# Sixteen instead of fourteen copies per slot on ScalarE in a decoder kernel on eight Trainium2 cores

## The chip, the cores and the metric

The kernel runs on the 8 cores of one Trainium2 chip (two dies of four cores). The cores exchange nothing; each one computes one of eight sequences. The metric is the device time of the slowest core in microseconds (us), the median of several executions. Engines are written as in the profile: PE is TensorE, ACT is ScalarE, DVE is VectorE, POOL is GpSimd, SP is SyncE, which starts the DMAs. PEld is the loading of PE's weights.

## The reference

Two decoder layers on x of 8 x 256 x 128 (sequences, tokens, features), float32, cut to what matters here:

```
x = x + rnn(layernorm(x))                       # gated recurrence over tokens, 256 states
x = x + cross_attention(layernorm(x), ctx, dist)  # 16 heads of width 8, bias -log(dist)
x = x + moe(layernorm(x))                       # 8 experts, top 2, capacity over all 8 sequences
x = x + linear_attention(layernorm(x))
x = x + mlstm(layernorm(x), ctx)
x = x + moe2(layernorm(x))                      # 8 experts, top 2, no capacity

# cross_attention, for each sequence and head:
scores = q @ k.T - log(dist + 1e-9) * |scale|   # 256 x 256
out    = softmax(scores) @ v
```

The capacity of the first mixture of experts counts the choices of all eight sequences. So every core computes the recurrence, the cross attention and the choice of experts for all eight sequences, and the rest for its own one only.

## The kernel before

Each engine has an instruction stream of its own, written out in full, and engines meet only at semaphores. A stream is put together from several lanes (`rnn`, `proj`, `attention`, `outcome`, `first_moe` and others). Each lane yields a number for the place of its next piece, and the pieces are merged in the order of these numbers. After that the order of a stream is fixed, and an instruction that waits holds up all that stand behind it on its engine.

The bulk of the program are eight **slots**, one for each sequence (slot 0 is the core's own), of 16 **units** each, numbered 0 to 127 through all slots. A unit is two heads of one half of the queries. It goes through these steps:

- PE computes the scores of a unit (L1037, two matmuls), two units ahead, into one of two score banks.
- DVE adds the distance bias to the scores and takes each row's minimum (L1572, two instructions and two that read the accumulator).
- ACT takes the exponential (L787, two instructions), into a ring of four buffers `prob`.
- PE transposes the probabilities (L1056, four transposes), two units behind, into bank 5 for even and bank 6 for odd units. Before it does so it waits until the copy of the unit two before has left that bank.
- The transposed probabilities are **copied** out of the bank into a ring of five buffers `pT`, three units behind (`COPY_LAG`). ACT does this copy at L774 or DVE at L1555.
- PE weighs the values with the copies of two units at once (L1078, 16 matmuls).

Which engine copies is set by `ACT_COPIES`: the units of a slot, counted from 0, whose copy ACT does. DVE does the others. PE waits at the semaphore of the engine that copied:

```
def copied_by_act(unit):
    return unit % UNITS in ACT_COPIES
...
if unit >= COPY_LAG and copied_by_act(unit - COPY_LAG):
    turned_copy(unit - COPY_LAG)
```

The last two lines stand in ACT's attention lane directly behind the exponentials of a unit; DVE's lane has the same two with `not copied_by_act`, about a unit behind its bias instructions.

In between, the other lanes place work for later slots. The recurrence of a coming sequence is spread over slots 0 to 5: PE's gate products (L924), ACT's tanh of the three gates (L711, two instructions each; the last pair of a sequence is the candidate gate), DVE's L1413 on the candidate gate (two instructions, which wait for the second tanh of that pair), L1508 and two scans (L1513), and PE's output product L933, which waits for the scans. Once per slot ACT also copies the weighed values of the slot before (`value`, L803), and PE multiplies them at L1111. The first mixture of experts of the own sequence is spread over slots 2 to 7: PE L1160, ACT L823, DVE L1703, PE L1141, ACT copy L828.

Of the kernel before, what the change touches and what calls it, by code (L numbers as in the profile page):

```python
# [58 lines left out]

TURN_LAG, COPY_LAG, WEIGH_LAG = 2, 3, 4  # L60

ACT_COPIES = (2, 3, 4, 5, 6, 7, 8, 9, 10, 11, 12, 13, 14, 15)


HV = HD + 1
# [21 lines left out]
def copied_by_act(unit):  # L87
    return unit % UNITS in ACT_COPIES

# [27 lines left out]
def decoder(nc, a, out):  # L117
    with ExitStack() as ctx:
# [3 lines left out]
        def sig(name, per):  # L122
            return Signal(nc, ctx, name, per)
# [213 lines left out]
        p_turned = sig("p_turned", UNITS)  # L337
        pT_dve = sig("pT_dve", UNITS - len(ACT_COPIES))
        pT_act = sig("pT_act", len(ACT_COPIES))
        pv_done = sig("pv_done", QUADS)  # L340
# [1616 lines left out]
```

How the kernel before makes its waits and increments, by code:

```python
        @block.sync  # L463
# [1 line left out]
            def load_x(k):  # L465
                if k >= 2:
                    sp.wait_ge(xn_ready[1].sem, xn_ready[1].at(k - 2, 1))
                if k == 2:
                    sp.wait_ge(x_kept.sem, 1)
                sp.dma_start(x_in[:, k % 2], a["x"][k]).then_inc(x_loaded[k % 2].sem, 16)
# [1 line left out]
            def load_ctx(k):  # L473
                if k >= 2:
                    sp.wait_ge(kv_psum.sem, kv_psum.at(k - 2, 1))
                sp.dma_start(ctxT_f[:, k % 2], a["ctxT"][k]).then_inc(ctxf_loaded[k % 2].sem, 16)
# [12 lines left out]
            def bounce_qk(k):  # L489
                sp.wait_ge(parts_ready.sem, k)
                if k == 1:
                    sp.wait_ge(first_qr[0], 32 * PARTS)
                    sp.wait_ge(first_qr[1], 16 * PARTS)
                else:
                    sp.wait_ge(qr_in.sem, qr_in.at(k - 2, qr_in.per))
                sp.dma_start(bounce_q.rearrange("a p t -> p a t"), qk_p[:, 0]).then_inc(bounced.sem, 16)
                k_to_dram(bounced.sem)
                sp.wait_ge(bounced.sem, bounced.at(k - 1, 48))
                if k >= 2:
                    sp.wait_ge(s_psum.sem, s_psum.at(k - 2, UNITS))
                spread(qr, bounce_q, 0, k % 2, qr_in.sem)
                spread(kr, bounce_k, 1, k % 2, qr_in.sem)
# [17 lines left out]
            setup_load(sp, att_pack[:], a["att_pack"], weights_in)  # L521
            load_ctx(1)
            sp.wait_ge(rnn_y.sem, 1)
            load_dist(1)
            sp.wait_ge(k_cut, PARTS)
            k_to_dram(k_out)
```

## Time and profile before

| | |
|---|---|
| time, median of 3 runs | 346.3 us (345.19 to 346.8) |
| the profiled execution | 348.29 us |
| its span on the slowest core (core 4) | 346.6 us |
| spans of the other cores | 341.2 to 344.0 us |
| busy on core 4: PE, PEld | 311.4 us (90%), 250.9 us (72%) |
| ACT, DVE, POOL | 244.4 us (71%), 233.9 us (68%), 69.6 us (20%) |
| slots 0 to 7, from the first score product of a slot to that of the next | 36 to 264 us |

The busy times are shares of the whole span. A share says little about a stage: in the slots three engines are close to full at once, so what a change is worth there is read from who waits for whom in one slot. An instruction's time as it is shown reaches to the end of its write; on ACT and DVE the next instruction starts before that, so a string of instructions takes less than the sum of their times.

### The profile page before, as it was taken

The page shows a single profiled execution, that of the slowest core. Times are in us where ns is not written, and L with a number is a line of the kernel's source. Part 1 is how long each engine was busy: PE and PEld are TensorE (multiplying, and loading weights), DVE is VectorE, ACT ScalarE, POOL GpSimd, SP SyncE. Part 2 cuts the span into 40 slices and gives each one's busy share as a digit, 9 for nine tenths or more (in the row PEclk, how much of TensorE's full clock was granted, in tenths as well). Part 3 has the DMA queues.
Part 4 walks back from the last instruction along what each step waited for, and adds up shares of the span by engine and source line. Part 5 has one row for each costly group of instructions (what it writes and reads, how often), then busy time and mean ns, then how long its engine had stood idle before and what let it go on. Part 6 is the DMA issues. An engine that isn't in the chain of part 4 may idle for free.

```text
span 346.6 us, 8399 instructions; the slowest of 8 cores (341.2 to 346.6 us)
## 1 busy us (share of the span) xinstructions
PE 311.4 (90%) x2821; PEld 250.9 (72%) x2821; DVE 233.9 (68%) x973; ACT 244.4 (71%) x560; POOL 69.6 (20%) x95
## 2 busy tenths in 40 slices
PE   2884986799999999999999999999998898988996
PEld 1673764577677777787787787778876686777996
DVE  3463675638998987989996988776672685554212
ACT  1774485779999989989989988998893250405451
POOL 5141141214224114115026014000000040130000
PEclk9998798879999999999999999999999999999999
DMA  6456116953923813912502602684040000000000
GB/s 188 150 175 151 26 39 140 208 178 73 223 59 113 209 33 84 223 48 61 139 3 61 140 2 62 144 237 124 2 122 3 0 0 0 2 0 2 2 2 15
DMA packets 26679, 29.83 MB, mean 86 GB/s; under 512 B 2876, under 2 KB 21700, under 8 KB 25428
## 3 DMA queue, kind: packets, MB, share of 16 engines
q1 hardware_dynamic: 26636, 29.29, 33.4%
q8 instruction: 23, 0.38, 0.5%
q14 instruction: 20, 0.16, 0.2%
HBM read 24.95 MB, written 4.33 MB: 84 GB/s over the span
## 4 chain that ended last, share of the span: by engine, by line
PE 60%; DVE 12%; DMA 9%; issue 8%; ACT 7%; SPq 2%; POOL 1%; DVEq 0%; POOLq 0%; ACTq 0%
PE bank L1056 12%; PE bank L1141 8%; PE bank L1078 7%; PE bank L1037 5%; PE bank L924 5%; PE bank L1327 4%; ACT prob L787 4%; DMA kr<-bounce_k 3%; PE bank L1160 3%; DMA bounce_k<-qk_p 2%; PE bank L911 2%; DVE mix L1572 2%; PE bank L916 2%; PE bank L933 2%; DVE mix L1413 1%
## 5 line engine op out<-in xcount | busy, mean ns | idle before, releaser
L787 ACT ACTIVATE prob<-mix,mneg 128x256 f32<-128x256 f32 x256 | 120.4, 510 | 15.2 <-DVE mneg L1572 15.1
L1572 DVE CUSTOM_DVE_ANT_0 mix<-bank,nb 128x256 f32<-128x256 f32 x256 | 97.2, 418 | 25.5 <-PE bank L1037 20.8
L1056 PE MATMUL bank<-rnn_pack,prob 128*128 128x128 f32 x512 | 82.6, 285 | 0.1
L774 ACT COPY pT<-bank 128x512 f32<-128x512 f32 x112 | 65.0, 580 | 9.9 <-PE bank L1056 9.4
L1056 PEld LDWEIGHTS bank<-rnn_pack,prob 128*128 128x128 f32 x512 | 58.8, 144 | 15.3 <-issue 12.4
L1037 PE MATMUL bank<-kr,qr 72*128 72x256 bf16 x256 | 50.6, 280 | 3.4 <-DMA kr<-bounce_k 2.5
L1078 PE MATMUL bank<-pT,v_pad 128*32 128x128 f32 x1024 | 42.1, 283 | 3.1 <-ACT pT L774 2.9
L1078 PEld LDWEIGHTS bank<-pT,v_pad 128*32 128x32 f32 x1024 | 24.7, 110 | 19.0 <-issue 11.4
L1037 PEld LDWEIGHTS bank<-kr,qr 72*128 72x128 bf16 x256 | 24.9, 101 | 10.6 <-DMA kr<-bounce_k 2.8
L1141 PE MATMUL bank<-w_down,hid 128*128 128x128 f32 x256 | 31.2, 276 | 0.0
L911 PE MATMUL bank<-idle_zeros 128*128 128x256 f32 x120 | 29.9, 398 | 1.0 <-ACT y_exp L834 1.0
L1141 PEld LDWEIGHTS bank<-w_down,hid 128*128 128x128 f32 x256 | 30.2, 192 | 0.5
L924 PE MATMUL bank<-n_rnn_xnT,rnn_pack 128*128 128x256 f32 x96 | 29.4, 418 | 1.1 <-ACT n_rnn_xnT L703 1.1
L911 PEld LDWEIGHTS bank<-idle_zeros 128*128 128x128 f32 x120 | 22.8, 197 | 4.6 <-ACT y_exp L834 1.1
L711 ACT ACTIVATE mix<-bank,b_rnn_half 128x256 f32<-128x256 f32 x48 | 20.8, 474 | 5.2 <-PE bank L924 5.1
L893 ACT ACTIVATE hid<-bank,later_pack 128x256 f32<-128x256 f32 x32 | 13.1, 476 | 11.9 <-PE bank L1327 11.7
L1572 DVE DVE_READ_ACCUMULATOR2_ANT mneg<- 128x1 f32 x256 | 21.2, 83 | 0.0
L924 PEld LDWEIGHTS bank<-n_rnn_xnT,rnn_pack 128*128 128x128 f32 x96 | 17.6, 211 | 3.4 <-ACT n_rnn_xnT L703 1.7
L631 POOL TENSOR_TENSOR mix<-mix,qk_p 128x512 f32<-128x512 f32 x7 | 8.1, 1163 | 54.9 <-DVE qk_p L1545 54.9
L933 PE MATMUL bank<-wd_rnn,mix 128*128 128x128 f32 x64 | 10.0, 304 | 10.0 <-DVE mix L1513 9.7
L1850 DVE SCALAR_TENSOR_TENSOR x_e<-bank,gate,x_e 128x128 f32<-128x128 f32 x16 | 4.9, 347 | 20.2 <-PE bank L1141 20.2
L703 ACT COPY n_rnn_xnT<-bank 128x256 f32<-128x256 f32 x10 | 3.8, 378 | 18.9 <-PE bank L916 18.9
(269 smaller groups left out, 451.1 us busy)
## 6 DMA issues: line engine op xcount, KB each, us to landing
kr<-bounce_k SPq DMA_DIRECT2D x24, 192.0 KB
w_up<-in_w_up SPq DMA_DIRECT2D x8, 512.0 KB, 8.6
w_down<-in_w_down SPq DMA_DIRECT2D x8, 512.0 KB, 10.6
qr<-bounce_q SPq DMA_DIRECT2D x21, 192.0 KB
nb<-in_dist SPq DMA_DIRECT2D x8, 256.0 KB, 5.5
bounce_k<-qk_p SPq DMA_DIRECT2D x8, 192.0 KB, 2.5
bounce_q<-qk_p SPq DMA_DIRECT2D x7, 192.0 KB, 2.1
later_pack<-in_later_pack SPq DMA_DIRECT2D x1, 1028.5 KB
```

Source lines behind the costliest of these rows:

```text
L711: ins = nc.scalar.activation(dst[:, e], gate_bank(k, g)[:, e * S:(e + 1) * S], ACT.Tanh, bias=b_rnn_half[:, g * EH + e:g * EH + e + 1], sc ...
L774: nc.scalar.copy(pT[:, unit % PT_RING], bank[TURN + unit % 2][:]).then_inc(pT_act.sem, 1)
L787: last = nc.scalar.activation(prob[:, unit % PROB_RING, j], sc[:, unit % SC_RING, j], ACT.Exp, scale=-1.0, bias=mneg[:, k % 2, col:col + 1])
L911: nc.tensor.matmul(bank[idle][:, 0:S], idle_zeros[:, 0:P], idle_zeros[:], start=True, stop=True)
L924: ins = nc.tensor.matmul(gate_bank(k, g)[:, half(e)], w_rnn[:, c * P:(c + 1) * P], n_rnn.xnT[:], start=True, stop=True)
L933: last = nc.tensor.matmul(bank[RNN][:, tok(n)], hT[:, e, tok(n)], wd_rnn[:, e], start=(e == 0), stop=(e == EH - 1))
L1037: last = nc.tensor.matmul(bank[SCORE + unit % 2][:, half(j)], qr[:, k % 2, h, tok(qt)], kr[:, k % 2, h, :], start=True, stop=True)
L1056: last = nc.tensor.transpose(bank[TURN + unit % 2][:, tok(NT * j + kt)], prob[:, unit % PROB_RING, j, tok(kt)], ident[:])
L1078: last = nc.tensor.matmul(bank[VALUE][g * GROUP:(g + 1) * GROUP, to:to + P], window, pT[:, unit % PT_RING, tok(NT * j + kt)], start=first, ...
L1141: last = nc.tensor.matmul(to[:, tok(n)], hid[:, e % HID_RING, c, tok(n)], w_down[:, e, c], start=(c == 0), stop=(c == FC - 1))
L1327: last = nc.tensor.matmul(bank[2 * (e % 2) + c2][:, half(c)], w_up[:, e, f:f + P], n_moe.xnT[:], start=True, stop=True)
L1572: last = nc.vector.tensor_tensor_reduce(sc[:, unit % SC_RING, j], bank[SCORE + unit % 2][:, j * S:(j + 1) * S], nb[:, k, qt], 1.0, BIG, AL ...
```

## The change

`ACT_COPIES` now holds all sixteen units of a slot. The diff:

```diff
-ACT_COPIES = (2, 3, 4, 5, 6, 7, 8, 9, 10, 11, 12, 13, 14, 15)
+ACT_COPIES = tuple(range(16))
```

The copies of units 0 and 1 of each slot, 16 in all, go from DVE's stream into ACT's. The streams of PE, POOL and SP keep their order; PE waits for ACT's semaphore `pT_act` where it waited for `pT_dve`.

ACT's stream in slot 5, before, from the exponential of unit 83 (unit 3 of the slot) on; `prob` rows are exponentials, the two `pT` rows with bank5 and bank6 copies of an even and an odd unit, `mix` rows tanh:

```order
L787 ACTIVATE prob<-mix,mneg 128x256
L711 ACTIVATE mix<-bank0,b_rnn_half 128x256
L803 COPY value<-bank7 128x512
L711 ACTIVATE mix<-bank0,b_rnn_half 128x256
L787 ACTIVATE prob<-mix,mneg 128x256 x5
L774 COPY pT<-bank5 128x512
L711 ACTIVATE mix<-bank0,b_rnn_half 128x256 x2
L787 ACTIVATE prob<-mix,mneg 128x256 x2
```

The same place of ACT's stream in the changed kernel:

```order
L787 ACTIVATE prob<-mix,mneg 128x256
L711 ACTIVATE mix<-bank0,b_rnn_half 128x256
L803 COPY value<-bank7 128x512
L711 ACTIVATE mix<-bank0,b_rnn_half 128x256
L787 ACTIVATE prob<-mix,mneg 128x256
L774 COPY pT<-bank5 128x512
L787 ACTIVATE prob<-mix,mneg 128x256 x2
L774 COPY pT<-bank6 128x512
L787 ACTIVATE prob<-mix,mneg 128x256 x2
L774 COPY pT<-bank5 128x512
L711 ACTIVATE mix<-bank0,b_rnn_half 128x256 x2
L787 ACTIVATE prob<-mix,mneg 128x256 x2
```

The string of five exponentials (the second of unit 83, two of 84, two of 85) is cut by the copies of units 80 and 81, and the tanh pair of the candidate gate (the `x2` row of L711) now stands behind both. It reads alike in slots 1 to 4, and in slot 6 without the tanh rows.

DVE's stream at the same place of slot 5, before (ISA rows are the bias instruction and the reading of its accumulator):

```order
L1548 CAST qk_p<-mix 128x2x256
L1555 COPY pT<-bank 128x512
L1572 ISA mix,mneg<-bank,nb 128x256
L1572 ISA mneg 128x1
L1572 ISA mix,mneg<-bank,nb 128x256
L1572 ISA mneg 128x1
L1555 COPY pT<-bank 128x512
```

And in the changed kernel:

```order
L1548 CAST qk_p<-mix 128x2x256
L1572 ISA mix,mneg<-bank,nb 128x256
L1572 ISA mneg 128x1
L1572 ISA mix,mneg<-bank,nb 128x256
L1572 ISA mneg 128x1
```

Both copies have left; what follows on DVE, up to L1413 and the scans, keeps its order.

ACT's stream in slot 7, before, from the value copy on (`hid` is the tanh of an expert):

```order
L803 COPY value<-bank7 128x512
L787 ACTIVATE prob<-mix,mneg 128x256 x3
L823 ACTIVATE hid<-bank0 128x512
L787 ACTIVATE prob<-mix,mneg 128x256 x2
L774 COPY pT<-bank5 128x512
```

And in the changed kernel:

```order
L803 COPY value<-bank7 128x512
L787 ACTIVATE prob<-mix,mneg 128x256
L774 COPY pT<-bank5 128x512
L787 ACTIVATE prob<-mix,mneg 128x256 x2
L774 COPY pT<-bank6 128x512
L823 ACTIVATE hid<-bank0 128x512
L787 ACTIVATE prob<-mix,mneg 128x256 x2
L774 COPY pT<-bank5 128x512
```

Here the two copies stand ahead of the tanh of an expert.

## Rows read from the trace of the kernel before

**Rows 1.** Busy time in slots 5, 6, 7: start:end, length, PE, PEld, DVE, ACT, POOL.
```profile
179.05:206.35 27.30, 27.04 (x295) 21.62 (x293) 23.06 (x98) 25.49 (x60) 6.62 (x8) 1.00 0.26 65
206.35:230.84 24.49, 23.37 (x271) 18.33 (x269) 17.52 (x81) 22.95 (x53) 4.06 (x4) 1.00 0.56 137
230.84:264.00 33.16, 31.60 (x370) 25.36 (x368) 20.38 (x88) 27.78 (x62) 0.43 (x2) 1.00 0.27 80
```

**Rows 2.** Groups by line: busy us, mean ns of one, idle before and its end.
```profile
L774 ACT COPY pT<-bank 128x512 f32<-128x512 f32 x112 | 65.0, 580 | 9.9 <-PE bank L1056 9.4
L1555 DVE COPY pT<-bank 128x512 f32<-128x512 f32 x16 | 11.1, 691 | 7.7 <-PE bank L1056 7.6
```

**Rows 3.** ACT's timeline in slot 5: start us, us, count at the end.
```profile
188.15 0.59 ACT L803 COPY value<-bank 128x512 f32<-128x512 f32 x1 [0.35 <-PE bank L1078]
188.64 0.48 ACT L711 ACTIVATE mix<-bank,b_rnn_half 128x256 f32<-128x256 f32 x1
189.00 2.10 ACT L787 ACTIVATE prob<-mix,mneg 128x256 f32<-128x256 f32 x5
191.00 0.57 ACT L774 COPY pT<-bank 128x512 f32<-128x512 f32 x1
191.47 0.84 ACT L711 ACTIVATE mix<-bank,b_rnn_half 128x256 f32<-128x256 f32 x2
...
196.94 0.91 ACT L787 ACTIVATE prob<-mix,mneg 128x256 f32<-128x256 f32 x2 [0.32 <-DVE mneg L1572]
```

**Rows 4.** PE's timeline in slot 5.
```profile
189.71 0.64 PE L1056 MATMUL bank<-rnn_pack,prob 128*128 128x128 f32 x4
...
192.43 0.38 PE L1037 MATMUL bank<-kr,qr 72*128 72x256 bf16 x2
...
196.39 1.13 PE L933 MATMUL bank<-wd_rnn,mix 128*128 128x128 f32 x8 [0.23 <-DVE mix L1513]
```

**Rows 5.** DVE's timeline in slot 5.
```profile
192.24 0.08 DVE L1572 DVE_READ_ACCUMULATOR2_ANT mneg<- 128x1 f32 x1
192.35 0.48 DVE L1413 SCALAR_TENSOR_TENSOR mix<-bank,b_rnn_twice,mix 128x256 f32<-128x256 f32 x1
193.03 0.42 DVE L1572 CUSTOM_DVE_ANT_0 mix<-bank,nb 128x256 f32<-128x256 f32 x1 [0.20 <-PE bank L1037]
...
194.97 1.27 DVE L1513 TENSOR_TENSOR_SCAN mix<-mix 128x256 f32<-128x256 f32 x2
```

**Rows 6.** Timeline of ACT and DVE in slot 2.
```profile
109.06 0.84 ACT L711 ACTIVATE mix<-bank,b_rnn_half 128x256 f32<-128x256 f32 x2
...
110.52 0.48 DVE L1413 SCALAR_TENSOR_TENSOR mix<-bank,b_rnn_twice,mix 128x256 f32<-128x256 f32 x1
...
110.91 0.41 DVE L1572 CUSTOM_DVE_ANT_0 mix<-bank,nb 128x256 f32<-128x256 f32 x1
```

**Rows 7.** PE's timeline in slot 6.
```profile
215.74 0.63 PE L1056 MATMUL bank<-rnn_pack,prob 128*128 128x128 f32 x4
...
216.52 0.65 PE L1078 MATMUL bank<-pT,v_pad 128*32 128x128 f32 x16
...
222.01 0.64 PE L1078 MATMUL bank<-pT,v_pad 128*32 128x128 f32 x16 [0.47 <-ACT pT L774]
```

**Rows 8.** ACT's timeline in slot 6.
```profile
214.67 1.31 ACT L787 ACTIVATE prob<-mix,mneg 128x256 f32<-128x256 f32 x3
216.16 0.91 ACT L787 ACTIVATE prob<-mix,mneg 128x256 f32<-128x256 f32 x2 [0.19 <-DVE mneg L1572]
...
221.28 0.59 ACT L774 COPY pT<-bank 128x512 f32<-128x512 f32 x1
```

**Rows 9.** ACT's timeline in slot 7.
```profile
246.41 0.37 ACT L828 COPY y_exp<-bank 128x256 f32<-128x256 f32 x1 [0.79 <-PE bank L1141]
```

**Rows 10.** PE's waits in slots 0 and 2: us in total, times, longest.
```profile
PE bank L1037 <- DMA kr<-bounce_k: 2.5, 1, 2.5
PE bank L933 <- DVE mix L1513: 0.5, 1, 0.5
```

## The prediction

> **What bounds the kernel now.** I read the busy time by slot first. In slot 5, 27.30 us long, PE is busy 27.04 us, ACT 25.49 and DVE 23.06 [rows 1]; slots 3 and 4 read the same within 0.3 us on PE and ACT. So PE sets the pace there, with ACT close behind. The copies come next: ACT's take 580 ns, DVE's 691 ns, and before both groups the engine's idle time ended with PE's transposes [rows 2]. No PE instruction is shown as waiting for a copy of DVE. In the waits of PE, the only wait inside slots 3, 4 and 5 is one of 0.2 us at L933 for DVE's scan, and slot 2 has the same one with 0.5 us [rows 4, 10]. Then I followed that wait back through the timelines of slot 5. L933 starts at 196.39, after the two scans, which start at 194.97. Ahead of them on DVE stand L1508, the second L1413, the bias of unit 88 at 193.03 and the first L1413 at 192.35. The bias was ended by PE: its scores lie at 192.43 + 0.38 [rows 4, 5]. The first L1413 starts where two things end within 0.01 us of each other: the reading of the accumulator ahead of it on DVE (192.32), and ACT's tanh pair (191.47 + 0.84 = 192.31), for which it waits at a semaphore [rows 3, 5]. The reader is to see that tie: whatever moves the tanh pair moves L1413.
>
> **What the change removes.** 16 copies of 691 ns leave DVE, two per slot, 1.4 us of a slot's 23 us. In slot 5 the DVE instructions between the copies and the first L1413 are released by PE's scores or by ACT, not by DVE's queue, so I book no gain for it; the bound on that is the third rival.
>
> **What it adds to ACT in a slot.** Two steps are taken from the string in slot 5 [rows 3]: five exponentials from 189.00 to 191.00, so 0.40 us from one start to the next, and 0.47 us from the copy's start to the next one's. With the copies put in, the second exponential of unit 83 still starts at 189.00, since the work ahead of it hangs on PE. Copy 80 starts at 189.40 and ends at 189.97. The exponentials of 84 follow at 189.87 and 190.27, copy 81 at 190.67, those of 85 at 191.14 and 191.54, copy 82 at 191.94 in place of 191.00: a lag of 0.94 us.
>
> The price could also be the copy's whole length, 0.58 us, if the next instruction could not start before its end. Then the lag is 1.16 us. The rows show the overlap in the same place and on the same tiles, so I take 0.47.
>
> The Trainium skill ("VectorE: DVE Perf Modes", the section on the TRN2 errata) gives a ScalarE operation from PSUM to SBUF 172 cycles plus one per element at 1.2 GHz, an estimate of 570 ns for 512 elements: near the row's length, not its step. By it as a step the lag is 1.14 us, which the upper price above covers.
>
> **Where the lag meets PE in slots 1, 3, 4 and 5.** First at the transposes of unit 82, which need bank 5 empty. They stood at 189.71. From the end of a copy to PE's start I take 0.14 us, from the one place where PE plainly waits for a copy: 221.28 + 0.59 to 222.01 [rows 7, 8]. So they start at 189.97 + 0.14 = 190.11, 0.40 us late.
>
> Second, and this decides, at the tanh pair. It starts 0.94 us later and ends at 193.25, so the first L1413 starts at 193.29. The bias of unit 88 stands behind it in DVE's queue and follows 0.39 us after (110.52 to 110.91 in slot 2, where nothing lies between) [rows 6]. That is 193.68 in place of 193.03, **0.65 us** late. By PE's scores alone, 0.40 us late, it would be 0.40. All that follows to L933 hangs on DVE: L1413, L1508, the scans. So L933 starts at 197.04, 0.65 us later, and the 0.40 us from above are contained in it. Behind L933 PE is full to the end of the slot, and nothing gives this back. ACT does recover: before the exponentials at 196.94 it waited 0.32 us for DVE, and DVE is now 0.65 late while ACT is 0.94 late; the difference of 0.29 fits into that wait [rows 3]. The next slot thus starts as this one did. Slots 1, 3 and 4 have the same rows at the same distances within 0.1 us. Four slots: 2.6 us.
>
> **Slot 2.** Here the gates of the own route hold DVE up, and the tanh pair (end 109.90) is 0.62 us ahead of L1413 at 110.52 [rows 6]. Late by 0.94 it ends at 110.84, L1413 starts at 110.88: **0.36 us**.
>
> **Slot 6.** It has no recurrence. Copy 96 goes behind the first exponential of the three at 214.67: 215.07 to 215.64. The transposes of 98 move from 215.74 to 215.78. Copy 97 starts at 216.34 (two exponentials more) and ends at 216.91. PE's weighing of units 96 and 97 moves from 216.52 to 217.05, 0.53 us. ACT's next exponential moves from 216.16 to 216.81, since the 0.19 us wait for DVE and a little more go. From there to the copy at 221.28 ACT has no gap, and PE waits for that copy [rows 7, 8]. So **0.65 us** stand at 222.01, contained in which are the 0.53.
>
> **Slots 0 and 7.** In slot 0 ACT has room, and slot 1 starts when PE has waited 2.5 us for the DMA of `kr` [rows 10]; POOL and SP, which lead up to that DMA, keep their order. In slot 7 the lag reaches the tanh of an expert, but ACT then waits 0.79 us for PE at the copy at 246.41 [rows 9], so it has little to carry on, and what PE takes from it in between keeps some room. I book nothing for either slot; if that room were not there, slot 7 would cost up to the lag, 0.94 us.
>
> **Sum.** 2.6 + 0.36 + 0.65 = 3.6 us. The profiled execution of 348.29 us becomes 351.9. It lies 2.0 us above the median of the runs; on the median of 346.3 the same sum gives **349.9 us**, 1.0% more. The ends: with a step of 0.58 us the four slots give 0.87 each, slot 2 0.58 and slot 6 0.87, together 4.9 us (351.2). If L1413 did not hang on the tanh pair, only the stalls at the copies would be left: 0.40 less the 0.23 us that PE waits at L933 anyway, in four slots 0.7, nothing in slot 2, 0.5 in slot 6, together 1.2 us (347.5).
>
> **The rivals.** *ACT becomes the bound.* If the lag were never won back, each of slots 1 to 7 would add 0.94 us: 6.6 us, 352.9. For it speaks that ACT is already busy 25.49 of 27.30 us; against it that 26.4 still leaves 0.9 us, and the wait at 196.94. It decides from the point on where ACT's waits in a slot sum to less than 0.94.
>
> *Nothing changes.* PE stays the fullest engine with 27.04 us against 26.4 for ACT, the rings of four and five buffers carry the lag, and the time stays at 346.3, give or take 0.7. For it speaks that PE hardly waits for a copy in slots 3 to 5. Against it speaks the tie at L1413, which no ring covers. It decides if the tanh pair has over 0.3 us of room. The Trainium skill ("Perfetto Trace Analysis", "Identifying the Most-Contended Engine") says that improvements come from the engine with the highest occupancy; read strictly, that is this rival. The Trainium skill, same page, under "Optimizing Scalar/DVE Operations", would move work to Scalar where DVE is saturated. The rows show the reverse order here: ACT is the fuller of the two in all three slots.
>
> *DVE's relief pays* (not slower). If the copies on DVE are what makes the scans late, L933's waits vanish: 0.5 in slot 2 and 0.2 to 0.3 in slots 1, 3, 4, 5, together 1.4 us, 344.9. For it speaks that both copies stand ahead of L1413 in the queue; against it, that the bias of unit 88 was ended by PE. It decides if L1413 can start before 192.3 in slot 5, for which the tanh pair would have to be earlier.
>
> **How the numbers follow.** My forecast gets 0.64, ACT as the bound 0.10, no change 0.18, DVE's relief 0.08. About 0.5%, or 1.7 us, is what a measurement of this kernel tells from no change. Slower by more: the first two, less the lower edge of the forecast, 0.70. Within: no change, that edge and most of the relief, 0.26. Faster: 0.04, if the relief also shortens slot 0. The likeliest case's own range is 347.5 to 351.2. The range for 8 in 10 reaches from 346.6, into the case of no change, to 352.9, where ACT is the bound.
>
> **What would show it.** In the changed profile: no L1555; L774 128 times at about 580 ns; in slots 1 and 3 to 5 the first L1413 on DVE idle before it for some 0.6 us until ACT's tanh, and PE's waits at L933 of about 0.5 us (0.23 + 0.65 less 0.40); a wait of about 0.4 us before the transposes of unit 2 of a slot; slots 3 to 5 each 0.65 us longer; DVE 11 us less busy. The forecast is wrong if the copies cost ACT another step than 0.47, if the tanh pair is released by something later than copy 82, or if ACT's lag passes into the next slot.

## The result, and the profile after

The changed kernel takes 351.39 us (median of 4 runs, 350.57 to 352.11) against 346.55 us of the kernel before, run beside it (345.19 to 348.66): a ratio of 1.013, 95% interval 1.0095 to 1.0166. The profiled run took 350.57 us, with a span of 348.8 us on core 6. The forecast was 349.9 us: the median lies 1.5 us above it and just outside the likeliest case's own range of 347.5 to 351.2, but within the range for 8 in 10.

Spans hide the place of a loss, since slot 0 and what follows slot 7 differ by up to 3.2 us from core to core. So I read the start of every slot from its first score matmul, and the end of slot 7 from the start of ACT's copy of its values (L803). From slot 2 on the lengths agree on all eight cores within 0.05 us where the granted clock is 1.00. (1.00 is 2.4 GHz. Core 4 before has 28.60 us in slot 1, at a mean granted clock of 0.89, so a part of it at the lower level; core 0, at 1.00, has 25.58. With that core 4 was the slowest by 2.6 us, and the profiled run of before is no measure of the median.) In us:

| slot | 1 | 2 | 3 | 4 | 5 | 6 | 7 | sum 2 to 7 |
|---|---|---|---|---|---|---|---|---|
| before | 25.6 to 26.0 | 28.32 | 27.30 | 27.53 | 27.30 | 24.48 | 33.20 | 168.1 |
| after | 26.1 to 26.8 | 28.70 | 27.97 | 28.35 | 27.97 | 25.15 | 33.07 | 171.2 |
| longer, core by core | 0.2 to 1.2 | 0.38 | 0.67 | 0.82 | 0.67 | 0.67 | -0.13 | 3.1 |
| forecast | 0.65 | 0.36 | 0.65 | 0.65 | 0.65 | 0.65 | 0 | 3.0 |

Busy time by slot after, on core 6 as all rows of this section (slots 5, 6, 7; columns as in [rows 1]):

```profile
176.35:204.32 27.97, 27.23 (x295) 21.66 (x292) 21.94 (x96) 26.44 (x62) 6.62 (x8) 1.00 0.24 63
204.32:229.47 25.15, 23.51 (x271) 18.42 (x269) 16.91 (x79) 23.79 (x55) 4.05 (x4) 1.00 0.57 149
229.47:262.55 33.08, 31.52 (x371) 25.40 (x369) 19.16 (x85) 28.55 (x65) 0.43 (x2) 1.00 0.22 68
```

ACT gained 0.95 us in slot 5 and DVE lost 1.12. The work of PE is the same (295 matmuls in slot 5) and the slot is 0.67 us longer, so look for waits. The group of copies, which answers to [rows 2], L1555 being gone:

```profile
L774 ACT COPY pT<-bank 128x512 f32<-128x512 f32 x128 | 75.2, 588 | 4.9 <-PE bank L1056 4.4
```

ACT's timeline in slot 5, the place of [rows 3]:

```profile
185.45 0.58 ACT L803 COPY value<-bank 128x512 f32<-128x512 f32 x1 [0.35 <-PE bank L1078]
...
186.70 0.58 ACT L774 COPY pT<-bank 128x512 f32<-128x512 f32 x1
187.17 0.92 ACT L787 ACTIVATE prob<-mix,mneg 128x256 f32<-128x256 f32 x2
187.98 0.59 ACT L774 COPY pT<-bank 128x512 f32<-128x512 f32 x1
188.44 0.92 ACT L787 ACTIVATE prob<-mix,mneg 128x256 f32<-128x256 f32 x2
189.25 0.59 ACT L774 COPY pT<-bank 128x512 f32<-128x512 f32 x1
189.72 0.86 ACT L711 ACTIVATE mix<-bank,b_rnn_half 128x256 f32<-128x256 f32 x2
```

From 186.70 to 187.17 and from 187.98 to 188.44 a copy takes 0.47 us of ACT's string, though it is shown with 0.58. Counted from the slot's start (176.35 here, 179.05 before), the copy of unit 82 starts at 12.90 in place of 11.95. PE in the same slot, as in [rows 4]:

```profile
186.09 1.08 PE L1111 MATMUL bank<-spot_wowr,value 128*128 128x108 f32 x8
187.43 0.63 PE L1056 MATMUL bank<-rnn_pack,prob 128*128 128x128 f32 x4 [0.26 <-ACT pT L774]
...
194.36 1.13 PE L933 MATMUL bank<-wd_rnn,mix 128*128 128x128 f32 x8 [0.45 <-DVE mix L1513]
```

And DVE, as in [rows 5]:

```profile
190.61 0.48 DVE L1413 SCALAR_TENSOR_TENSOR mix<-bank,b_rnn_twice,mix 128x256 f32<-128x256 f32 x1 [0.57 <-ACT mix L711]
191.02 0.41 DVE L1572 CUSTOM_DVE_ANT_0 mix<-bank,nb 128x256 f32<-128x256 f32 x1
...
192.94 1.27 DVE L1513 TENSOR_TENSOR_SCAN mix<-mix 128x256 f32<-128x256 f32 x2
```

The tie of before is broken: L1413 stands idle for 0.57 us and ACT's tanh is named. From the slot's start, the transposes of unit 82 are 0.42 us later than before, L1413 0.96, the bias of unit 88 0.69, L933 0.67. The wait ahead of the transposes is shown with 0.26 only: L1111 ahead of them is shown with 1.08 us in both traces, but before, the transposes started 0.92 us after it (188.79 to 189.71). So 0.16 us of the delay lie under the time shown for L1111, and the wait as shown is smaller than the delay. Slot 6 on PE, the two weighings of [rows 7]:

```profile
215.05 0.65 PE L1078 MATMUL bank<-pT,v_pad 128*32 128x128 f32 x16 [0.43 <-ACT pT L774]
...
220.65 0.64 PE L1078 MATMUL bank<-pT,v_pad 128*32 128x128 f32 x16 [0.56 <-ACT pT L774]
```

They are 0.56 and 0.67 us later in the slot; 0.53 and 0.65 were forecast.

Slot 1 is not like slot 5. L1413 waits 0.57 us for the tanh there too (core 6), but PE pays earlier, at a weighing, and has no wait at L933; before, 0.30 to 0.33 us stood at L933 there and none at the weighing. On all eight cores this wait is 0.58 to 0.60 us:

```profile
80.54 0.64 PE L1078 MATMUL bank<-pT,v_pad 128*32 128x128 f32 x16 [0.58 <-ACT pT L774]
```

In slot 7 the 0.79 us that ACT waited before L828 [rows 9] are gone; the 0.71 before the next L823, for PE, stood there before as well:

```profile
244.92 0.37 ACT L828 COPY y_exp<-bank 128x256 f32<-128x256 f32 x1
246.01 0.60 ACT L823 ACTIVATE hid<-bank 128x512 f32<-128x512 f32 x1 [0.71 <-PE bank L1160]
```

### The profile page after: what moved, and what is told of

Its sections match the earlier page's. It is cut to its first block, busy times and chain, and to the rows that moved or that the text cites. A ratio compares the mean times of both kernels' runs of the same rounds, so it can differ in the third digit from the quotient of the medians.

```text
span 348.8 us, 8399 instructions; the slowest of 8 cores (345.4 to 348.8 us)
## 1 busy us (share of the span) xinstructions
PE 311.7 (89%) x2821; PEld 250.9 (72%) x2821; DVE 225.7 (65%) x957; ACT 251.2 (72%) x576; POOL 69.6 (20%) x95
## 4 chain that ended last, share of the span: by engine, by line
PE 58%; DVE 12%; ACT 11%; issue 9%; DMA 4%; POOL 2%; SPq 1%; DVEq 0%; POOLq 0%; ACTq 0%
PE bank L1056 11%; PE bank L1141 8%; PE bank L1078 8%; ACT prob L787 6%; PE bank L1037 5%; PE bank L1327 5%; PE bank L924 4%; PE bank L1160 3%; ACT pT L774 3%; PE bank L911 2%; PE bank L933 2%; DMA bounce_k<-qk_p 2%; PE bank L916 2%; DVE mix L1572 2%; ACT mix L711 1%
## 5 line engine op out<-in xcount | busy, mean ns | idle before, releaser
L787 ACT ACTIVATE prob<-mix,mneg 128x256 f32<-128x256 f32 x256 | 123.1, 520 | 12.2 <-DVE mneg L1572 11.9
L1056 PE MATMUL bank<-rnn_pack,prob 128*128 128x128 f32 x512 | 80.8, 280 | 1.3 <-ACT pT L774 1.3
L774 ACT COPY pT<-bank 128x512 f32<-128x512 f32 x128 | 75.2, 588 | 4.9 <-PE bank L1056 4.4
L1056 PEld LDWEIGHTS bank<-rnn_pack,prob 128*128 128x128 f32 x512 | 56.2, 140 | 17.1 <-issue 13.9
L1037 PE MATMUL bank<-kr,qr 72*128 72x256 bf16 x256 | 49.6, 276 | 0.7 <-DMA qr<-bounce_q 0.4
L1078 PE MATMUL bank<-pT,v_pad 128*32 128x128 f32 x1024 | 41.2, 278 | 4.9 <-ACT pT L774 4.8
L924 PE MATMUL bank<-n_rnn_xnT,rnn_pack 128*128 128x256 f32 x96 | 28.6, 409 | 1.1 <-ACT n_rnn_xnT L703 1.1
L711 ACT ACTIVATE mix<-bank,b_rnn_half 128x256 f32<-128x256 f32 x48 | 21.0, 484 | 4.6 <-PE bank L924 4.4
L933 PE MATMUL bank<-wd_rnn,mix 128*128 128x128 f32 x64 | 10.0, 303 | 10.5 <-DVE mix L1513 10.1
L1327 PE MATMUL bank<-n_moe_xnT,w_up 128*128 128x256 f32 x64 | 17.9, 434 | 0.0
```

Of the source, the lines that this page charges most:

```text
L711: ins = nc.scalar.activation(dst[:, e], gate_bank(k, g)[:, e * S:(e + 1) * S], ACT.Tanh, bias=b_rnn_half[:, g * EH + e:g * EH + e + 1], sc ...
L774: nc.scalar.copy(pT[:, unit % PT_RING], bank[TURN + unit % 2][:]).then_inc(pT_act.sem, 1)
L787: last = nc.scalar.activation(prob[:, unit % PROB_RING, j], sc[:, unit % SC_RING, j], ACT.Exp, scale=-1.0, bias=mneg[:, k % 2, col:col + 1])
L924: ins = nc.tensor.matmul(gate_bank(k, g)[:, half(e)], w_rnn[:, c * P:(c + 1) * P], n_rnn.xnT[:], start=True, stop=True)
L933: last = nc.tensor.matmul(bank[RNN][:, tok(n)], hT[:, e, tok(n)], wd_rnn[:, e], start=(e == 0), stop=(e == EH - 1))
L1037: last = nc.tensor.matmul(bank[SCORE + unit % 2][:, half(j)], qr[:, k % 2, h, tok(qt)], kr[:, k % 2, h, :], start=True, stop=True)
```

## The experiments

Slots named without a core are the lengths of nearly all cores; for each kernel they are set against the table above. The diffs show the lines that matter; "unit 2" or "unit 8" is a unit counted from the start of its slot, so unit 82 is unit 2 of slot 5.

### One half of the change at a time

```diff
-ACT_COPIES = tuple(range(16))
+ACT_COPIES = tuple(range(1, 16))            # unit 1 only
+ACT_COPIES = (0,) + tuple(range(2, 16))     # unit 0 only
```

> ACT copies unit 1 of each slot in addition to the fourteen, DVE keeps unit 0: half of the change. Two-step theory (a stall of PE at the transposes of unit 2, and ahead of it in weight the candidate tanh behind the copies on ACT): ACT's lag is one step, 0.47 us, and bank 5 is emptied by DVE as before, so there is no wait of PE for a copy at unit 2. The bias of unit 8 comes 0.47 + 0.04 + 0.39 after the old end of the tanh, 0.18 us late: slots 1, 3, 4, 5 and 6 each 0.18 us longer, slot 2 unchanged, together 0.9 us. Rival, ACT's fill alone sets the price: half of what the whole change costs in each slot, 0.33 us in slots 3, 5 and 6 and 0.2 in slot 2, together about 2.1 us. Rival, only the stall at the copy counts: nothing at all.

> ACT copies unit 0 of each slot in addition to the fourteen, DVE keeps unit 1: the other half. Two-step theory: the lag is again 0.47 us, so the tanh alone would cost 0.18 us; but PE's transposes of unit 2 wait for ACT's copy of unit 0 as in the changed kernel, 0.40 us, and carry the scores and the bias of unit 8 with them: slots 1, 3, 4 and 5 each 0.40 us longer, slot 6 0.18, slot 2 nothing, together 1.8 us, twice the other half. Rival, ACT's fill alone sets the price: the same as the other half, slot by slot.

Measured against before, slots 2 to 7. Unit 1 only: -0.10, 0.19, 0.12, 0.19, 0.19, -0.20; ratio 1.0037 (1.001 to 1.0065). Unit 0 only: 0.13, 0.41, 0.34, 0.41, 0.19, -0.20; ratio 1.0113 (1.0049 to 1.0177). The views of PE's waits in slot 5 (us in total, times, longest) tell the two apart, first unit 1 alone, then unit 0 alone:

```profile
PE bank L933 <- DVE mix L1513: 0.4, 1, 0.4
```

```profile
PE bank L1056 <- ACT pT L774: 0.3, 1, 0.3
PE bank L933 <- DVE mix L1513: 0.2, 1, 0.2
```

ACT is equally full in both (25.98 and 25.97 us in slot 5) and one costs twice the other, so ACT's fill does not set the price. What decides is which wait the copy moves: with unit 1 the tanh alone, with unit 0 the transposes of unit 2 as well. Slot 2 is 0.10 shorter with unit 1 alone, which was not expected: PE's wait at L933 there is 0.42 us in place of 0.51, so DVE's relief seems to be worth that much where the tanh is still ahead of DVE.

### The lag on ACT without a new wait for PE

```diff
+                    elif unit >= COPY_LAG:
+                        nc.scalar.copy(junk[(unit - COPY_LAG) % UNITS], twice_x)
```

`junk` are two tiles that nobody reads, `twice_x` is a weight tile.

> The kernel before, with two copies of 128x512 more on ACT, from a weight tile into a tile that nobody reads, at the places where the changed kernel has the copies of units 0 and 1; DVE keeps the real copies, so PE waits for nothing new. Two-step theory: the candidate tanh comes two steps late, and if a step is 0.47 us here too, slots 3 and 5 are 0.65 us longer through DVE's L1413 alone, slot 4 about the same, slot 2 0.36, slot 6 0.65; the wait at L933 is about 0.9 us, since PE has no stall ahead of it. The stall at the transposes is contained in that figure and does not add to it. Rival, the stall of PE at the transposes of unit 2 is what the change costs: nothing in slots 1 to 5.

Slots 2 to 7: 0.49, 0.75, 0.67, 0.74, 0.74, 0.15 longer; ratio 1.0177 (1.011 to 1.0244). In slot 5 of core 4, which starts at 174.24, ACT (L796 is the added copy; line numbers are shifted by 2 to 4):

```profile
184.59 0.61 ACT L796 COPY mix<-row_pack 128x512 f32<-128x512 f32 x1
185.10 0.91 ACT L789 ACTIVATE prob<-mix,mneg 128x256 f32<-128x256 f32 x2
```

PE there, with the transposes of unit 2, a weighing and the output product:

```profile
184.90 0.64 PE L1060 MATMUL bank<-rnn_pack,prob 128*128 128x128 f32 x4
...
189.95 0.64 PE L1082 MATMUL bank<-pT,v_pad 128*32 128x128 f32 x16 [0.29 <-ACT pT L776]
...
192.31 1.13 PE L937 MATMUL bank<-wd_rnn,mix 128*128 128x128 f32 x8 [0.46 <-DVE mix L1517]
```

And DVE's first product on the candidate gate:

```profile
188.57 0.48 DVE L1417 SCALAR_TENSOR_TENSOR mix<-bank,b_rnn_twice,mix 128x256 f32<-128x256 f32 x1 [1.06 <-ACT mix L713]
```

The transposes of unit 2 stand at 10.66 us in the slot, as before: no stall there. Yet the slot is 0.75 us longer. A copy from SBUF has a step of 0.51 us (184.59 to 185.10), so the lag is 1.02 in place of 0.94, which raises the forecast of 0.65 to 0.73; L1417 is 1.03 late and the output product 0.73. So the tanh alone gives the whole price, without PE's stall at the transposes. One detail was missed: PE pays it at two places, 0.29 at the weighing, for a late copy of ACT, and 0.46 at the output product, not 0.9 at the latter.

The Trainium skill ("Perfetto Trace Analysis", "Optimizing Scalar/DVE Operations") gives ScalarE an overhead of about 93 ns an operation on SBUF and 51 ns on PSUM, and says that the shown latency is longer because its write part overlaps with the next instruction. The trace agrees with both: the steps, 0.51 us from SBUF and 0.47 from PSUM, differ by 0.04, and the shown lengths, 0.61 and 0.58, are longer than the steps.

### The tanh pair ahead of the third copy

```diff
-yield rnn_at(k, step + 0.015 * e)
+yield rnn_at(k, 0.5984 if g == 2 and k >= 3 else step + 0.015 * e)
```

> The changed kernel, with the candidate tanh pair placed ahead of the copy of unit 2 on ACT in slots 1 to 5, one step earlier. Two-step theory: L1413 no longer waits for ACT, the bias of unit 8 is left with the 0.40 us of PE's stall, and slots 3 and 5 are 0.25 us shorter than in the changed kernel, 0.40 longer than before; the copy of unit 2 is late in turn and PE waits some 0.3 us at the transposes of unit 4, which the wait at L933 takes up. Rival, the tanh pair was not what held the scans, or the transposes of unit 4 hand the wait on: no shorter, up to 0.3 us longer than in the changed kernel.

Slots 2 to 7: 0.13, 0.41, 0.57, 0.41, 0.67, -0.12 longer than before; slots 3 and 5 are 0.26 shorter than in the changed kernel. Ratio 1.007 (1.0045 to 1.0095). PE in slot 5 of core 0, transposes of units 2 and 4 and the output product:

```profile
186.10 0.63 PE L1056 MATMUL bank<-rnn_pack,prob 128*128 128x128 f32 x4 [0.26 <-ACT pT L774]
...
189.39 0.63 PE L1056 MATMUL bank<-rnn_pack,prob 128*128 128x128 f32 x4 [0.19 <-ACT pT L774]
...
192.77 1.13 PE L933 MATMUL bank<-wd_rnn,mix 128*128 128x128 f32 x8
```

DVE, L1413 and the bias of unit 8:

```profile
188.80 0.48 DVE L1413 SCALAR_TENSOR_TENSOR mix<-bank,b_rnn_twice,mix 128x256 f32<-128x256 f32 x1
189.41 0.42 DVE L1572 CUSTOM_DVE_ANT_0 mix<-bank,nb 128x256 f32<-128x256 f32 x1
```

L1413 no longer waits, and the bias comes 0.41 late, by PE's scores alone. Moving one pair of instructions by one place gave back the difference between 0.67 and 0.41. The new stall of 0.19 fits into the wait at L933, which is gone.

### DVE's relief taken away

```diff
+if unit >= COPY_LAG and (unit - COPY_LAG) % UNITS < 2:
+    nc.vector.scalar_tensor_tensor(junk[(unit - COPY_LAG) % UNITS], twice_x, 1.0, twice_x, ALU.add, ALU.mult)
```

> The changed kernel, with two operations on 128x512 (about 0.69 us each) added to DVE where the two copies stood, on tiles that nobody reads: it takes away DVE's relief and nothing else. Two-step theory: DVE's relief was worth nothing in slots 1 and 3 to 6, all within 0.05 us of the changed kernel; slot 7, which was 0.12 us shorter after the change, tells whether that came from DVE's relief (33.2 again) or from ACT's order (33.08 as in the changed kernel). Rival, the relief gave back a part of the price: each slot 0.2 us or more longer than in the changed kernel.

> The changed kernel with two operations on eight columns added to DVE where the two copies stood, in place of the two on 128x512 of the earlier run, which had made slot 4 0.23 us shorter (28.13 in place of 28.36). There DVE had paused 0.21 us after L1693 and the bias that follows. If that pause hangs on which instruction of DVE's stream stands there, slot 4 is 28.13 again; if it hangs on DVE's time, 28.36. All other slots as in the changed kernel.

With the large operations slots 2, 3, 5, 6 and 7 are 28.71, 27.98, 27.98, 25.16 and 33.08, as in the changed kernel within 0.01; with the small ones the same. The work that left DVE was worth nothing, and nothing in slot 7 either. The added operations don't wait for PE's transposes, as the copies did, so this kernel gives DVE its work back but not that wait. The kernel with added copies on ACT covers it: there DVE keeps its real copies, and the price of slots 3 and 5 is what the tanh's lag alone gives (0.75 and 0.74 for 0.73). The ratios to before are 1.0125 (1.0097 to 1.0153) and 1.0108 (1.0067 to 1.0149). Slot 4 alone differs: 28.13 with either, 28.36 in the changed kernel. There DVE's timeline in the changed kernel, on core 4, has two gaps behind L1693, of which the trace names no cause:

```profile
155.69 0.15 DVE L1693 TENSOR_TENSOR gk<-later_pack 128x4 f32<-128x4 f32 x1
156.06 0.43 DVE L1572 CUSTOM_DVE_ANT_0 mix<-bank,nb 128x256 f32<-128x256 f32 x1 [0.21 <-DVE gk L1693]
...
156.62 0.43 DVE L1572 CUSTOM_DVE_ANT_0 mix<-bank,nb 128x256 f32<-128x256 f32 x1
```

With the small operations added (on eight columns instead of 512; lines shifted by 2), the first gap stays and the second bias follows after 0.35 us in place of 0.56:

```profile
154.43 0.15 DVE L1695 TENSOR_TENSOR gk<-later_pack 128x4 f32<-128x4 f32 x1
154.79 0.42 DVE L1574 CUSTOM_DVE_ANT_0 mix<-bank,nb 128x256 f32<-128x256 f32 x1 [0.22 <-DVE gk L1695]
...
155.14 0.42 DVE L1574 CUSTOM_DVE_ANT_0 mix<-bank,nb 128x256 f32<-128x256 f32 x1
```

Operations of 128x8 and of 128x512 do the same, so DVE's time is not what the gap hangs on. Whether it is the number of instructions ahead of it, and what happens there, stays open.

### Is the wait at L933 a loss that could be had back?

The product and its reader later, without and with the change:

```diff
-yield rnn_at(k, 0.80)      # PE, L933
+yield rnn_at(k, 0.80) + (0.0375 if k >= 2 else 0)
-yield rnn_at(k, 0.89)      # DVE, L1516
+yield rnn_at(k, 0.89) + (0.0545 if k >= 2 else 0)
-yield proj_at(k, 0.02)
+yield proj_at(k, 0.02) + (0.006 if k >= 2 else 0)
```

> The kernel before, with the same two pieces placed later. If PE sets the pace there and its wait at L933 is a real loss, the waits of 0.23 us in slots 1, 3, 4 and 5 and of 0.5 us in slot 2 go, 1.4 us together, about 345 us. Rival, ACT or DVE would have held PE up by as much a little later: no slot is shorter by more than 0.1 us. Together with the run of the changed kernel with the same edit this gives the price of the change when the wait at L933 is covered: 0.40 us in slots 1, 3, 4 and 5 by the two-step theory, nothing if L933 were the only place, 0.65 if the price is not taken there.

> The changed kernel, with PE's output product L933 placed behind the scores, the weighing and the transposes that follow it (1.28 us of PE work), and DVE's L1516, which reads it, behind one more bias. If the price is taken at L933's wait for the scans (two-step theory), this work covers the wait of 0.45 us in slots 1, 3, 4, 5 and that of slot 2; what is left of the change is the stall of 0.40 us at the transposes of unit 2. Against the changed kernel slots 1 to 5 are each about 0.5 us shorter, 2.4 us together; against the kernel before slots 3 to 5 are 0.15 to 0.2 us longer. Rival, the late bias of unit 8 holds PE up elsewhere too (its exponential, its transposes): the wait moves there and slots 3 to 5 stay within 0.1 us of the changed kernel's.

Both expectations failed. On the kernel before, slots 3 and 5 became 0.51 us longer (27.81), on the changed one 0.52 (28.49); ratios 1.0119 (1.0077 to 1.016) and 1.0266 (1.0212 to 1.0319). Slot 1 of before grew more, by 1.5 to 2.0 us; why stays open. PE in slot 5 of before with the edit, core 4:

```profile
193.14 0.39 PE L1037 MATMUL bank<-kr,qr 72*128 72x256 bf16 x2 [0.81 <-DVE mneg L1572]
...
194.53 1.06 PE L933 MATMUL bank<-wd_rnn,mix 128*128 128x128 f32 x8
```

The scores that now come first need a score bank, and the bias that empties it stands behind the scans on DVE. In its old place L933 had filled that time. So the next pair of kernels also puts that bias ahead of the scans:

```diff
-yield rnn_at(k, 0.61)      # DVE, L1508 and the scans
+yield rnn_at(k, 0.61 if k < 2 else 0.82)
```

> The kernel before, with L933 and L1516 late as in the earlier run, and on DVE the bias of unit 9 of a slot ahead of L1508 and the scans. In the earlier run PE waited 0.81 us for that bias at the next scores, since it stood behind the scans. Theory: L933 in its old place hid that wait, and the scans are paid once, at whichever comes first; with the bias ahead of them and 1.28 us of PE work ahead of L933 neither waits: slots 3 to 5 are 0.2 us shorter than in the kernel before, slot 2 0.5, together 1.3 us, about 345 us. Rival, ACT at its fill of 25.5 of 27.3 us sets the slot by then: no shorter than before by more than 0.05 us.

> The changed kernel with the same edits that gave the kernel before nothing: L933 and L1516 late, and the bias of unit 9 ahead of L1508 and the scans. In the kernel before PE's wait then moved to the weighing of units 6 and 7 of a slot, 0.39 us for ACT's copy. Theory: the late bias of unit 8 (0.65 us) goes through ACT's exponential into that copy, and PE pays there what it paid at L933: slots 3 and 5 within 0.1 us of the changed kernel's 27.97. Rival, only the scans carry the lag: slots 3 and 5 0.2 us or more shorter than in the changed kernel.

On before, slots 3 to 7 are as they were (27.30, 27.53, 27.30, 24.48, 33.21), where 0.2 us less was expected for 3 to 5, and slot 2 is 0.30 shorter, where 0.5 was expected; on the changed kernel slots 3 and 5 are 28.27, 0.30 longer than without, where no more than 0.1 was expected. The place of the wait in slot 5, before and then changed, both with the edits:

```profile
PE bank L1078 <- ACT pT L774: 0.4, 1, 0.4
```

```profile
PE bank L1078 <- ACT pT L774: 0.9, 1, 0.9
PE bank L1056 <- ACT pT L774: 0.3, 1, 0.3
```

PE now waits at the weighing for ACT's copy, and the change adds 0.5 us to that wait. So in these four kernels the wait that was removed at L933 came back on another edge: at the scores, then at the weighing. The ratios, 1.0116 (1.0083 to 1.0149) and 1.027 (1.021 to 1.033), lie above what the slots from 2 on explain. Slot 1 is longer by 0.66 at a clock of 1.00 (26.24 on core 4 of before with the edits), and single cores show a low clock in slots 1 or 2 (0.89 in slot 1 of core 5, 0.85 in slot 2 of core 0, where that slot took 31.99 us). I didn't separate the two.

### The other way: thirteen copies

```diff
-ACT_COPIES = (2, 3, 4, 5, 6, 7, 8, 9, 10, 11, 12, 13, 14, 15)
+ACT_COPIES = (3, 4, 5, 6, 7, 8, 9, 10, 11, 12, 13, 14, 15)
```

> One copy fewer on ACT than in the kernel before: units 0, 1 and 2 of each slot on DVE. Theory: before the first L1413 two things tie, the tanh pair on ACT and DVE's own queue, so that ACT's relief of one step, 0.47 us, buys nothing, and the third copy of 0.69 us on DVE stands between the biases of units 5 and 6, ahead of L1413: slots 1, 3, 4 and 5 0.3 to 0.6 us longer, about 1.5 to 2 us together. Rival, the tie is ACT's alone (the fuller ACT, the longer the slot, at 0.3 us a copy): slots 3 to 5 0.2 us or more shorter.

Slots 2 to 7: 0.41, 0.26, 0.26, 0.26, 0.38, 0.46 longer, 2.0 us together; ratio 1.0064 (1.0038 to 1.0091). PE waits 0.5 us at L933 in slot 5. DVE there, the third copy and the first L1413:

```profile
187.21 0.69 DVE L1555 COPY pT<-bank 128x512 f32<-128x512 f32 x1 [0.29 <-PE bank L1056]
...
189.73 0.48 DVE L1413 SCALAR_TENSOR_TENSOR mix<-bank,b_rnn_twice,mix 128x256 f32<-128x256 f32 x1
```

L1413 has no wait for ACT in front of it now; DVE's own queue holds it. The tie is real from both sides: one copy more on DVE (0.26 us) or on ACT (0.12 to 0.41) makes slots 3 to 5 longer.

### A share for each slot

```diff
+DVE_COPIES = {2: (0,), 6: (0, 1, 5), 7: (0,)}    # other slots (0, 1)
+                    if unit == early + 4:        # early: unit 5 of slot 6
+                        turned_copy(early)
```

> The kernel before with the share of the copies set slot by slot: DVE copies units 0 and 1 in slots 0, 1, 3, 4, 5 as before; unit 0 alone in slots 2 and 7; and units 0, 1 and 5 in slot 6, the copy of unit 5 on DVE behind the bias of unit 9, where DVE stands idle. From the earlier run with unit 1 on ACT: slot 2 0.10 us shorter, slot 7 0.20. In slot 6 PE waited 0.47 us at the weighing for ACT's copy of unit 5, the third in a string without a gap; on DVE that copy can end 0.7 us earlier: slot 6 0.3 to 0.45 us shorter. Together 0.7 us, about 0.2 per cent, less than the times can tell, but visible slot by slot. Rival, DVE's tanh product of the expert behind that copy is late and holds PE up: slot 6 no shorter.

Slot 6 is 24.14, 0.34 shorter; slot 2 only 0.05 shorter, and slot 7 not at all (33.22). The ratio is 0.9989 (0.9957 to 1.0022): no difference that the times can tell. In slot 6 of core 3 DVE copies unit 5 (lines shifted by up to 3), and PE's weighing follows without the wait of [rows 7]:

```profile
216.63 0.69 DVE L1555 COPY pT<-bank 128x512 f32<-128x512 f32 x1 [1.04 <-PE bank L1056]
```

```profile
217.47 0.65 PE L1078 MATMUL bank<-pT,v_pad 128*32 128x128 f32 x16
```

So the 0.20 of slot 7 in the two half kernels was no gain of that slot's own order. With unit 1 alone, PE has the 0.20 already 4.1 us into slot 7, while the copy of the slot's unit 0 starts at some 10 us (239.64 in the changed kernel, whose slot 7 starts at 229.47); slot 6, 0.19 longer there, hands it back. In the changed kernel PE is 0.20 early at the same place and 0.12 early from 13.7 us on.

## Why the prediction was right, and where it was not

Pairs such as "0.95 for 0.94" are measured for forecast.

**The removal.** That DVE's two copies gain nothing came true, by the kernel that puts DVE's work back and the one that keeps its copies (with unit 1 alone on ACT slot 2 did gain 0.10). One reading behind it was wrong: in slot 5 of before DVE runs without a gap from the second copy (188.71) to 190.69, so these instructions did hang on DVE's queue. What cuts the queue's hold is the 0.17 us that the bias at 191.22 then waits for ACT's exponentials. DVE is 8.2 us less busy (225.7 against 233.9), not 11: the row's 691 ns overlap with the next instruction, as ACT's do, and I had summed lengths.

**ACT's lag.** 0.95 for 0.94, with the step of 0.47. The upper price, 0.58, is out.

**The two meetings with PE.** 0.42 for 0.40 at the transposes, 0.67 for 0.65 at L933, and the larger contains the smaller: 0.41 with the stall and the tanh in time, 0.75 with the tanh alone at a lag of 1.02. Both together do not add. The signs in slots 3 to 5 came as forecast, 0.57 us before L1413 for 0.6 and 0.45 before L933 for 0.5; the wait at the transposes is shown with 0.26 for 0.4.

**Slots 2 and 6.** 0.38 for 0.36, 0.67 for 0.65. In slot 2 L1413 now waits 0.58 us for ACT on core 6, so there too the tanh took the lead.

**Slots that missed.** Slot 4 is 0.82 for 0.65: with DVE's unexplained gap gone it is 0.60. Slot 7 gives back 0.13, where nothing was booked, so of slot 6's 0.67 a part is only lent. In slot 1 the path was wrong: the forecast took it for the same as slots 3 to 5, but PE pays at the weighing for ACT's copy and not at L933. Its size can be read in spite of the range of 0.2 to 1.2, most of which comes from a wait of up to 0.42 us for DVE near the slot's start: the shortest slot 1 took 25.57 us before, 26.13 in the changed kernel and 26.24 in the kernel with small operations on DVE, 0.56 to 0.67 for 0.65. So the size came about right, by another path than the one forecast. With the 3.1 of slots 2 to 7 that makes some 3.7 us. The ratio gives an interval of 3.3 to 5.8 us on 346.55, and its middle, 4.5, is more than the slots show; the rest lies outside slots 1 to 7 and was not settled.

**The lower end was mis-sized.** If L1413 did not hang on the tanh, I had put 0.40 less the 0.23 that PE waits at L933 anyway, 0.17 a slot. The kernel with unit 0 alone shows 0.41, and the 0.2 us before L933 stand there as before. The stall delays PE's scores, the scores the bias, and the bias the scans, so the wait at L933 moves along and covers nothing. The kernel with the tanh pair ahead shows 0.41 too; there the wait at L933 is gone, but a stall of 0.19 at the transposes of unit 4 is new.

**The rivals.** ACT as the bound falls with the two half kernels: same fill, 0.19 and 0.41. "Nothing changes" falls with slots 2 to 6. DVE's relief falls, and its price was wrong too: I had 1.4 us for the waits at L933, but without these waits slots 3 to 5 of before are as long as they were, since PE then waits for ACT's copy; only slot 2 gained, 0.30. The Trainium skill ("Perfetto Trace Analysis", "Identifying the Most-Contended Engine") looks for improvement at the engine with the highest occupancy. Read strictly, as in the rival, it leaves slot 5 as it was. Measured, work moved between the second and the third engine cost 0.67 us in that slot, in which PE had the same work.

## What to carry to other kernels

Here two engines arrived at one instruction within 0.01 us, and moving work in either direction cost time: look for such ties before reading shares. Price a moved operation by its step from start to start, carry it along its engine to the next instruction that others wait for, and of two delays that meet there take the larger, not the sum. Do this slot by slot: a slot that looks the same (slot 1 here) can pay at another place. The small, steady wait at L933 was cover for another one: ask what stands behind such a wait before booking it as a gain.

## What the runs showed of the hardware

In one kernel DVE operations from SBUF to SBUF and POOL's work slowed each other where they ran at the same time. With two of 128x512 added per slot, POOL's groups on core 0 grew from 1158 and 1567 ns in the changed kernel

```profile
L637 POOL TENSOR_SCALAR nb<-nb,dscale_abs 128x512 f32<-128x512 f32 x7 | 11.0, 1567 | 0.0
L634 POOL TENSOR_TENSOR qk_p<-mix,qk_p 128x512 bf16<-128x512 f32 x7 | 8.1, 1158 | 9.3 <-DVE qk_p L1548 9.3
```

to 1485 and 1876 ns (lines shifted by 2):

```profile
L639 POOL TENSOR_SCALAR nb<-nb,dscale_abs 128x512 f32<-128x512 f32 x7 | 13.1, 1876 | 0.0
L636 POOL TENSOR_TENSOR qk_p<-mix,qk_p 128x512 bf16<-128x512 f32 x7 | 10.4, 1485 | 10.2 <-DVE qk_p L1550 10.2
L1579 DVE SCALAR_TENSOR_TENSOR x_late<-row_pack 128x512 f32<-128x512 f32 x8 | 6.9, 861 | 0.0
```

With operations of eight columns in their place the two groups took 1160 and 1571 ns, as without. The means hide what lies beside what. In slots 2 to 6 on core 0 the first DVE operation starts 0.16 us ahead of the first POOL operation and keeps its 0.68 us, while the POOL operation takes 1.54 in place of 1.16. The second DVE operation starts while that one runs and takes 0.96 to 0.97 us, and the POOL operation behind takes 2.00 in place of 1.57. In slot 0, where they don't run together, none is longer (0.69, 1.16, 1.57). Slots 2, 3, 5, 6 and 7 were no longer than in the changed kernel, so POOL had room.
